# One question to the routing flag instead of one per turn, and straight code for the 48 batches behind it

## The chip, the core and the metric

The kernel runs on one core of one Trainium2 chip. The metric is the device time of one execution in microseconds (us); lower is better. The core has five instruction streams that run side by side and meet only at semaphores: TensorE (PE, matmuls and transposes), VectorE (DVE), ScalarE (ACT), GpSimd (POOL) and SyncE (SP, here only DMA issues). In the rows PEld is TensorE's weight load, and a trailing q (DVEq, PEldq) is an engine's sequencer, which also runs branches and register loads.

## What is computed

`x` holds 64 batches of 512 tokens of 512 numbers. A first layer adds to each token a gated projection of its normalised self and a row picked from 77 scanned context patches. A second layer is a mixture of eight experts with top-2 routing, each expert with a list of bounded length:

```python
x = x + tanh(g_xattn) * xattn(layernorm(x), ctx, lens)      # 64 x 512 tokens
# second layer, on layernorm(x):
CAPACITY = 1024
top_vals, top_ids = top_k(x_flat @ router_w.T + router_b, 2)
for e in range(8):
    tok, slot = nonzero(top_ids == e, size=CAPACITY)         # the first 1024 tokens that chose e
    y = (xin @ W[e]) * silu(xin @ V[e]) @ W_out[e]           # xin = x_flat[tok]
    out = out.at[tok].add(y * w)
```

Only the first 1024 tokens that chose an expert count for it. Once all eight lists are full, no later token can enter one, and the routing of all later batches has no effect on the output.

## The kernel before

The work falls into two stages. `mix` (lines 109 to 942) goes through the 64 batches, computes the first layer, stores it, and beside this routes tokens into the lists (`tokens_dram`). `experts` (from line 945) then runs the eight experts on the lists. The change touches `mix` alone.

In `mix` each engine has its own program, written out by hand, and the engines wait for each other by counting semaphores. Four batches make a turn, 16 turns (0 to 15) make the stage; the four batches of a turn use the four sets of buffers (`x_in`, `c_in`, `x1`, ...). A batch has four tiles of 128 tokens. For a tile, ACT normalises it (`xn`, line 599), TensorE transposes it (`turn_tile`, line 465), ACT and DVE split the transpose in a high and a low part (`xt_hi`, line 605, and `xt_lo`, line 734), TensorE makes twelve matmuls of it (`project`, lines 488 to 490) and two for the context (lines 507 and 508), and DVE adds `x` (`add_tile`, line 741). Once per batch TensorE runs `depool` (lines 474 to 476) for the batch to come; it needs `patch_hi` of ACT and `patch_lo` of POOL (line 392). POOL also computes the inverse roots (lines 388 and 397) and, for a routed batch, issues eight indirect DMAs that enter its tokens in the lists (line 403). TensorE, ACT and DVE have routing steps of their own between these (`route_step`), three batches behind.

Whether a turn still routes is asked at run time. DVE computes `active`: 0 if the shortest list has 1024 entries, else 1 (`raise_flag`, lines 829 to 834, in the last batch of a routed turn). TensorE, ACT, DVE and POOL each load this flag in a register at the start of every turn from 2 on (`value_load`, line 312, an instruction TENSOR_LOAD), branch on it (line 313) and run one of two bodies, the turn with routing or the turn without. Turns 0 and 1 are straight code with routing. Turns 2 to 14 are one loop (`Fori`, line 318) with both bodies in it, the one without routing last; turn 15 follows as straight code with a flag and two bodies of its own. A `hold` at the end of each routed turn but the first makes every engine wait for that turn's flag. SP's program (the loads of `x_in`, `c_in` and `p_in` and the stores of `x1`) has its own loop (line 375), without a flag.

Of the kernel before, what the change touches and what calls it, by code (L numbers as in the profile page):

```python
# [38 lines left out]
GROUP = 4  # L39
# [17 lines left out]
def hold(eng, sem, count, passed):  # L57

    eng.wait_ge(sem, count)
    eng.sem_inc(passed)  # L60
# [48 lines left out]
def mix(nc, io, x1_dram, tokens_dram, shared):  # L109

    MARKS = 13
    with ExitStack() as ctx:
# [147 lines left out]
        passed = sem("passed_mix")  # L260
# [19 lines left out]
        least_ready = sem("least_ready")  # L280
        flag_ready = sem("flag_ready")
# [13 lines left out]
        ]  # L295
        CONSTS = DMA * (len(LOADS) + 2)
        LAST = BATCH // GROUP - 1
        ENTRIES = TOP_K * TPB * DMA
        STEPS = (2 * TPB + 2) + 3 + 9

        def there(row):

            return not isinstance(row, int) or 0 <= row < BATCH

        def turns(eng, turn, after, rest=None):


            turn(0, True, False)
            turn(1, True, False)

            def flagged(body, otherwise):
                flag = eng.value_load(active[0:1, 0:1], min_val=0, max_val=1)
                with eng.If(flag > 0):
                    body()
                with eng.Else():
                    otherwise()

            with eng.Fori(2, LAST) as g:
                flagged(lambda: turn(g, True, False), lambda: turn(g, False, False))
            flagged(lambda: turn(LAST, True, True), lambda: turn(LAST, False, True))  # L320
            flag = eng.value_load(active[0:1, 0:1], min_val=0, max_val=1)
            with eng.If(flag > 0):
                for b in range(BATCH, BATCH + 3):
                    after(b, b % GROUP)
                if rest:
                    rest()

        with nc.Block() as block:

            @block.sync  # L330
            def _(eng):
# [42 lines left out]
                turn(0)  # L374
                with eng.Fori(1, LAST) as g:
                    turn(g)

                eng.wait_ge(w_lo_ready, KC)
                load_quarter(eng, io, shared.weights[:].rearrange("p (m c h) -> p m c h", m=2, c=KC), 0, 0, shared.first_loaded)
                turn(LAST, last=True)  # L380

            @block.gpsimd
            def _(eng):
                def root(b, k):

                    eng.wait_ge(spread_ready, 2 * (b + 1))
                    wait_count(eng, normed, TPB * (b - 1))
                    eng.tensor_tensor(scale[k % 2][:], spread[k % 2][:], half[:], ALU.pow).then_inc(scale_ready, 1)

                def lo_patch(row, k):  # L390
                    eng.wait_ge(patch_hi_ready, row + 1)
                    eng.tensor_tensor(patch_lo[k % 2][:], patch[k % 2][:], patch_hi[k % 2][:].bitcast(F32), ALU.subtract).then_inc(patch_lo_ready, 1)

                def r_root(r, k):
                    eng.wait_ge(r_spread_ready, r + 1)
                    wait_count(eng, r_normed, TPB * (r - 1))
                    eng.tensor_tensor(r_scale[k % 2][:], r_spread[k % 2][:], half[:, 0:TPB], ALU.pow).then_inc(r_scale_ready, 1)

                def enter(r, k):

                    hold(eng, routed, r + 1, passed)
                    for s in range(TOP_K * TPB):
                        eng.indirect_dma_start(
                            tokens_dram, bass.IndirectOffsetOnAxis(slot[k][:, s:s + 1], 0), rows[k][:, s % TPB, :], None,
                            bounds_check=EXPERTS * CAPACITY - 1, oob_is_err=False).then_inc(entered[k], DMA)

                def route_roots(b, k):
                    if there(b - 1):
                        r_root(b - 1, (k - 1) % GROUP)

                def route_enter(b, k):
                    if there(b - 3):
                        enter(b - 3, (k - 3) % GROUP)

                eng.wait_ge(const_set, 4)
                root(0, 0)
                for c in range(KC):
                    eng.wait_ge(w_hi_ready, c + 1)
                    eng.tensor_tensor(w_lo[:, c, :], w_raw[:, c, :], w_hi[:, c, :].bitcast(F32), ALU.subtract).then_inc(w_lo_ready, 1)
                lo_patch(0, 0)  # L420
                root(1, 1)

                def turn(g, routing, last):
                    for k in range(GROUP):
                        b = GROUP * g + k
                        if not (last and k == GROUP - 1):
                            lo_patch(b + 1, (k + 1) % GROUP)
                        if not (last and k >= GROUP - 2):
                            root(b + 2, (k + 2) % GROUP)
                        if routing:  # L430
                            route_roots(b, k)
                            if k == GROUP - 1 and not (isinstance(g, int) and g == 0):
                                for i in range(GROUP):
                                    hold(eng, entered[i], ENTRIES * g, passed)
                            route_enter(b, k)
                    if routing and not (isinstance(g, int) and g == 0):
                        hold(eng, flag_ready, g, passed)

                def after(b, k):
                    route_roots(b, k)  # L440
                    route_enter(b, k)

                def fill_lists():

                    for i in range(GROUP):
                        hold(eng, entered[i], ENTRIES * (BATCH // GROUP), passed)
                    hold(eng, free_ready, 1, passed)
                    for s in range(EXPERTS * ET):
                        eng.indirect_dma_start(
                            tokens_dram, bass.IndirectOffsetOnAxis(free_slot[:, s:s + 1], 0), blank[:], None,  # L450
                            bounds_check=EXPERTS * CAPACITY - 1, oob_is_err=False).then_inc(blanked, DMA)
                    eng.wait_ge(blanked, DMA * EXPERTS * ET)

                turns(eng, turn, after, fill_lists)
                eng.drain()

            @block.tensor
            def _(eng):
# [101 lines left out]
                def turn(g, routing, last):  # L560
                    for k in range(GROUP):
                        b = GROUP * g + k
                        end = last and k == GROUP - 1
                        for t in range(TPB):
                            n = TPB * b + t
                            if not (end and t == TPB - 1):
                                turn_tile(n + 1, (t + 1) % 2)
                            if t == TPB - 1 and not end:
                                depool(b + 1, k + 1)
                            mix_tile(n, b, k, t, lambda: route_step(b, k, t) if routing else None)  # L570
                    if routing and not (isinstance(g, int) and g == 0):
                        hold(eng, flag_ready, g, passed)

                def after(b, k):
                    for t in range(TPB):
# [5 lines left out]
            def _(eng):  # L581
# [48 lines left out]
                def route_step(g, b, k, t):  # L630
                    r = b - 2
                    if there(r):
                        slot_k = (k - 2) % GROUP
                        if t == 0:
                            eng.wait_ge(r_shift_ready, r + 1)
                            if not isinstance(r, int) or r >= GROUP:
                                eng.wait_ge(entered[slot_k], ENTRIES * (g if k >= 2 else g - 1))
                        eng.activation(rows[slot_k][:, t, 0:D], x1[slot_k][:, t, :], ACT.Identity,
# [10 lines left out]
                def turn(g, routing, last):  # L649
                    for k in range(GROUP):  # L650
# [3 lines left out]
                        for t in range(TPB):  # L654
# [12 lines left out]
                                hi_pool(b + 1, nk)  # L667
                            if routing:
                                route_step(g, b, k, t)
                    if routing and not (isinstance(g, int) and g == 0):  # L670
                        hold(eng, flag_ready, g, passed)

                def after(b, k):
                    for t in range(TPB):
# [5 lines left out]
            def _(eng):  # L680
# [148 lines left out]
                def raise_flag(g):  # L829

                    eng.wait_ge(taken_ready, GROUP * g)
                    eng.tensor_reduce(least[:], taken[:], AX_X, ALU.min).then_inc(least_ready, 1)
                    eng.wait_ge(least_ready, g)
                    eng.tensor_scalar(active[:], least[:], float(CAPACITY), None, ALU.is_lt).then_inc(flag_ready, 1)

                def route_step(b, k, t):
# [63 lines left out]
                def turn(g, routing, last):  # L900
                    for k in range(GROUP):
# [3 lines left out]
                        for t in range(TPB):  # L905
# [8 lines left out]
                                patches(b + 1, nk)  # L914
                                onehots(b + 1, g + 1 + (k + 1) // GROUP, nk)
                            if routing:
                                if t == 1 and k == GROUP - 1 and not (isinstance(g, int) and g == 0):
                                    raise_flag(g)
                                route_step(b, k, t)
                            if t == TPB - 1:  # L920
# [2 lines left out]
                                if not end:  # L923
                                    lo_pool(b + 1, nk)
                            add_tile(n, g, k, t)
                    if routing and not (isinstance(g, int) and g == 0):
                        hold(eng, flag_ready, g, passed)

                def after(b, k):
                    for t in range(TPB):  # L930
# [393 lines left out]
```

## Time and profile before

| | us |
|---|---|
| median of 3 runs | 2312.33 |
| lowest and highest run | 2308.57, 2313.53 |
| profiled execution, first to last instruction (its span) | 2307.7 |
| `mix`, from the start to the first transpose of `experts` | 1218.5 |
| TensorE busy, whole span | 2178.0 (94%) |
| mean granted TensorE clock, whole span | 0.969 |

The profiled execution has no time of its own beside its span; the span is 4.6 us under the median and 0.9 us under the lowest run. In the rows further down a number in brackets behind an instruction is the time for which its engine had sat idle before it, with what ended that; "issue" means that the engine waited for nothing that the profile shows as work. The granted clock is 1.00 at TensorE's full 2.4 GHz and 0.50 at 1.2 GHz.

### The profile page before, as it was taken

Reading aid. Unit: us, or ns where it says so; the run is one execution under the profiler, and the core shown is the slowest. Engines: PE = TensorE matmul, PEld = TensorE weight load, DVE = VectorE, ACT = ScalarE, POOL = GpSimd, SP = SyncE. Lnnn points to the kernel's source line nnn. Section 1 sums busy time; section 2 is a strip of 40 time slices with the busy share of each in tenths; the row PEclk is TensorE's granted clock in tenths of the full one; section 3 lists DMA queues with packets and bytes.
Section 4 is the critical chain, followed back from the end, with each engine's and each line's share of the span. In section 5 each row is a group of like instructions: output and inputs, shape, how many; then the busy total and the mean of one; then the engine's idle time right before and its main releaser. Section 6 shows DMA issues by size and latency. Waiting matters only on the chain. (4 is left out here: it accounts for less than half of the span.)

```text
span 2307.7 us, 32235 instructions
## 1 busy us (share of the span) xinstructions
PE 2178.0 (94%) x10461; PEld 1798.3 (78%) x10461; DVE 1178.6 (51%) x2596; ACT 833.1 (36%) x1353; POOL 422.3 (18%) x391
## 2 busy tenths in 40 slices
PE   6999998889888898888998999999999999999998
PEld 4888887778777787777887888888888888888887
DVE  7888786556555565555654334243333424333341
ACT  3566564344334443434443313132231313223130
POOL 2155544111111111111110020111102020110202
PEclk8999999999999999999999999999999999999999
DMA  4466534353333533344335142233214223321301
GB/s 134 133 239 233 195 106 131 131 173 130 130 130 130 173 130 130 131 139 164 130 118 169 60 133 74 96 100 105 91 60 131 73 95 100 104 91 63 128 28 55
DMA packets 161907, 280.85 MB, mean 122 GB/s; under 512 B 23439, under 2 KB 61647, under 8 KB 161775
## 3 DMA queue, kind: packets, MB, share of 16 engines
q1 hardware_dynamic: 140164, 227.09, 30.5%
q0 software_dynamic: 18560, 50.63, 6.3%
q10 hardware_dynamic: 3051, 1.73, 0.3%
q8 instruction: 39, 0.64, 0.1%
q14 instruction: 93, 0.76, 0.1%
HBM read 178.39 MB, written 111.64 MB: 126 GB/s over the span
## 5 line engine op out<-in xcount | busy, mean ns | idle before, releaser
L488 PE MATMUL ps_o<-w_hi,xt_hi 128*128 128x512 f32 x1024 | 433.9, 424 | 86.5 <-issue 86.5
L490 PE MATMUL ps_o<-w_hi,xt_lo 128*128 128x512 f32 x1024 | 410.5, 401 | 0.0
L489 PE MATMUL ps_o<-w_lo,xt_hi 128*128 128x512 f32 x1024 | 410.5, 401 | 0.0
L605 ACT ACTIVATE xt_hi<-ps_t 128x512 fp32r<-128x512 f32 x256 | 152.5, 596 | 455.6 <-PE ps_t L465 455.6
L488 PEld LDWEIGHTS ps_o<-w_hi,xt_hi 128*128 128x128 f32 x1024 | 198.9, 194 | 125.4 <-issue 88.7
L741 DVE SCALAR_TENSOR_TENSOR x<-ps_o,gate,x_in 128x512 f32<-128x512 f32 x256 | 191.7, 749 | 192.3 <-PE ps_o L508 192.0
L734 DVE TENSOR_TENSOR xt_lo<-ps_t,xt_hi 128x512 fp32r<-128x512 f32 x256 | 176.8, 691 | 193.7 <-issue 122.0
L1268 DVE TENSOR_TENSOR prod<-ps_a,silu 128x512 f32<-128x512 f32 x128 | 88.5, 692 | 301.8 <-PE ps_a L1119 280.3
L490 PEld LDWEIGHTS ps_o<-w_hi,xt_lo 128*128 128x128 f32 x1024 | 198.5, 194 | 45.4
L1076 POOL DMA_INDIRECT out_x<-new,this_ids x64 | 68.3, 1067 | 873.2 <-DVE new L1279 873.2
L489 PEld LDWEIGHTS ps_o<-w_lo,xt_hi 128*128 128x128 f32 x1024 | 200.2, 196 | 34.9
L1210 ACT ACTIVATE h_hi<-prod 128x512 fp32r<-128x512 f32 x128 | 80.9, 632 | 370.1 <-DVE prod L1268 370.1
L599 ACT ACTIVATE xn<-x_in,shift,scale 128x512 f32<-128x512 f32 x256 | 206.4, 806 | 2.5 <-DVE shift L714 2.5
L1117 PE MATMUL ps_y<-o_hi,h_hi 128*128 128x512 f32 x512 | 205.0, 400 | 0.0
L1117 PE MATMUL ps_g<-t_hi,wv_hi 128*128 128x512 f32 x512 | 200.3, 391 | 1.5 <-DVE t_lo L1230 1.5
L1119 PE MATMUL ps_y<-o_hi,h_lo 128*128 128x512 f32 x512 | 200.2, 391 | 0.0
L1119 PE MATMUL ps_g<-t_hi,wv_lo 128*128 128x512 f32 x512 | 199.9, 390 | 0.0
L1118 PE MATMUL ps_g<-t_lo,wv_hi 128*128 128x512 f32 x512 | 199.8, 390 | 0.0
L1118 PE MATMUL ps_y<-o_lo,h_hi 128*128 128x512 f32 x512 | 199.4, 389 | 0.0
L1118 PE MATMUL ps_a<-t_lo,wv_hi 128*128 128x512 f32 x512 | 199.3, 389 | 0.0
L1117 PE MATMUL ps_a<-t_hi,wv_hi 128*128 128x512 f32 x512 | 199.3, 389 | 0.0
L1119 PE MATMUL ps_a<-t_hi,wv_lo 128*128 128x512 f32 x512 | 199.3, 389 | 0.0
(132 smaller groups left out, 3459.0 us busy)
## 6 DMA issues: line engine op xcount, KB each, us to landing
x_in<-in_x SPq DMA_DIRECT2D x64, 1024.0 KB
out_x<-x SPq DMA_DIRECT2D x63, 1024.0 KB, 5.3
c_in<-in_ctx SPq DMA_DIRECT2D x64, 308.0 KB
tok<-tokens_dram SPq DMA_DIRECT2D x64, 256.0 KB, 2.8
o_raw<-in_W_out SPq DMA_DIRECT2D x64, 256.0 KB, 4.5
weights<-in_W SPq DMA_DIRECT2D x16, 512.0 KB, 3.9
weights<-in_V SPq DMA_DIRECT2D x16, 512.0 KB, 5.6
wv_raw<-in_W SPq DMA_DIRECT2D x16, 512.0 KB, 3.8
```

The source lines that it names most:

```text
L488: eng.matmul(ps_o[j][:], xt_hi[j][:, own], w_hi[:, c, :], start=c == 0, stop=False)
L489: eng.matmul(ps_o[j][:], xt_hi[j][:, own], w_lo[:, c, :], start=False, stop=False)
L490: eng.matmul(ps_o[j][:], xt_lo[j][:, own], w_hi[:, c, :], start=False, stop=False)
L599: eng.activation(xn[t % 2][:], x_in[k][:, t, :], ACT.Identity, bias=shift[k % 2][:, t:t + 1], scale=scale[k % 2][:, t:t + 1]).then_inc(nor ...
L605: eng.activation(xt_hi[j][:], ps_t[j][:], ACT.Copy).then_inc(hi_ready, 1)
L734: eng.tensor_tensor(xt_lo[j][:], ps_t[j][:], xt_hi[j][:].bitcast(F32), ALU.subtract).then_inc(lo_ready, 1)
L741: eng.scalar_tensor_tensor(x1[k][:, t, :], ps_o[t % 2][:], gate[:], x_in[k][:, t, :], ALU.mult, ALU.add).then_inc(x1_ready, 1)
L1117: eng.matmul(out, s_hi, m_hi, start=first, stop=False)
L1118: eng.matmul(out, s_hi, m_lo, start=False, stop=False)
L1119: return eng.matmul(out, s_lo, m_hi, start=False, stop=last)
L1210: eng.activation(h_hi[:, h, s * HALF:(s + 1) * HALF], prod[s][:], ACT.Copy).then_inc(h_hi_ready, 1)
L1268: eng.tensor_tensor(prod[s][:], ps_a[s][:], silu[s][:], ALU.mult).then_inc(prod_ready, 1)
```

## The change

The flag is raised once, in turn 3, after the lists of the first twelve batches are counted. Turns 0 to 3 are straight code with routing. Then each of the four engines loads the flag once. If it is 1, the old scheme runs from turn 4 on (a loop with a flag per turn, and turn 15 behind it). If it is 0, turns 4 to 15 run as straight code without routing and without any flag.

```diff
+        ROUTED = 4
+        def judged(g):
+            return not isinstance(g, int) or g >= ROUTED - 1
         def turns(eng, turn, after, rest=None):
-            turn(0, True, False)
-            turn(1, True, False)
+            for g in range(ROUTED):
+                turn(g, True, False)
             def flagged(body, otherwise):
                 flag = eng.value_load(active[0:1, 0:1], min_val=0, max_val=1)
...
-            with eng.Fori(2, LAST) as g:
-                flagged(lambda: turn(g, True, False), lambda: turn(g, False, False))
-            flagged(lambda: turn(LAST, True, True), lambda: turn(LAST, False, True))
+            def still_open():
+                with eng.Fori(ROUTED, LAST) as g:
+                    flagged(lambda: turn(g, True, False), lambda: turn(g, False, False))
+                flagged(lambda: turn(LAST, True, True), lambda: turn(LAST, False, True))
+            def all_full():
+                for g in range(ROUTED, LAST):
+                    turn(g, False, False)
+                turn(LAST, False, True)
+            flagged(still_open, all_full)
...
-                    if routing and not (isinstance(g, int) and g == 0):
-                        hold(eng, flag_ready, g, passed)
+                    if routing and judged(g):
+                        hold(eng, flag_ready, g - ROUTED + 2, passed)
...
-                                if t == 1 and k == GROUP - 1 and not (isinstance(g, int) and g == 0):
+                                if t == 1 and k == GROUP - 1 and judged(g):
                                     raise_flag(g)
```

The `hold` is changed in the same way on all four engines. SP's program and the whole of `experts` stay as they are.

DVE at the end of a turn without routing, in the kernel before: the last `add_tile` of the turn, then the loop's branch back (line 318); the flag that follows here is that of turn 15, in the loop the same three rows stand at the body's start.

```order
L730 TENSOR_TENSOR pool_lo<-ps_d,pool_hi 78x512
L741 SCALAR_TENSOR_TENSOR x_3<-ps_o,gate,x_in 128x512
L315 UNCONDITIONAL_BRANCH
L318 REGISTER_ALU
L318 COMPARE_AND_BRANCH
L312 TENSOR_LOAD active
L312 ISA x2
L313 COMPARE_AND_BRANCH
L734 TENSOR_TENSOR xt_lo<-ps_t,xt_hi 128x512
```

The same place on DVE in the changed kernel, between turns 4 and 5 of the straight code:

```order
L745 TENSOR_TENSOR pool_lo<-ps_d,pool_hi 78x512
L756 SCALAR_TENSOR_TENSOR x_3<-ps_o,gate,x_in 128x512
L749 TENSOR_TENSOR xt_lo<-ps_t,xt_hi 128x512
L713 BN_STATS tile_stats<-x_in 128x6
L729 SCALAR_TENSOR_TENSOR shift<-moments,scale 128x4
```

The three branches and the flag's load between `add_tile` and the next `xt_lo` are gone. (Lines of the changed kernel lie 15 further down.)

TensorE in the changed kernel at the end of turn 3, where the one flag is asked; the branch on line 318 goes to the straight code if the flag is 0, and the rows behind it are the start of the loop for open lists:

```order
L523 MATMUL ps_o<-pool_lo,onehot 128x512
L317 TENSOR_LOAD active
L317 ISA x2
L318 COMPARE_AND_BRANCH
L325 UNCONDITIONAL_BRANCH
L317 TENSOR_LOAD active
L317 ISA x2
```

And the place to which that branch goes, behind the whole loop and its turn 15:

```order
L523 MATMUL ps_o<-pool_lo,onehot 128x512
L320 UNCONDITIONAL_BRANCH
L480 MATMUL ps_t<-eye,xn 128x128 x4
L503 MATMUL ps_o<-w_hi,xt_hi 128x512
L504 MATMUL ps_o<-w_lo,xt_hi 128x512
```

Of TensorE's rows some 1200 lie between the two places (in the kernel before, the branch in the loop passed over one routed turn's some 350), and on DVE some 610. TensorE, ACT, DVE and POOL all take this one jump.

## Rows read from the trace of the kernel before

**Rows 1.** The page's first line.

```profile
span 2307.7 us, 32235 instructions
```

**Rows 2.** Waits, 370 to 1100 us: who <- for what: us, times, longest us.

```profile
DVE xt_lo L734 <- issue: 114.8, 11, 10.8
...
PE ps_o L488 <- issue: 86.5, 11, 8.8
```

**Rows 3.** Timeline around turn 7's start: start us, us, engine, line, instruction [idle before].

```profile
590.55 0.69 DVE L734 TENSOR_TENSOR xt_lo<-ps_t,xt_hi 128x512 fp32r<-128x512 f32 x1 [10.32 <-issue]
...
591.34 0.77 PE L488 MATMUL ps_o<-w_hi,xt_hi 128*128 128x512 f32 x1 [7.80 <-issue]
```

**Rows 4.** A stretch around it: us, busy PE, PEld, DVE, ACT, POOL, PEclk, DMA, GB/s.

```profile
586.00:596.20 10.20, 4.86 (x12) 3.83 (x13) 4.36 (x8) 1.81 (x3) 1.27 (x1) 0.50 0.31 109
```

**Rows 5.** Timeline of PE, `depool` of batches that follow each other inside turns 5 and 7.

```profile
473.13 0.47 PE L474 MATMUL ps_d<-patch_hi,decay_hi 78*78 78x512 f32 x1
...
488.40 0.47 PE L474 MATMUL ps_d<-patch_hi,decay_hi 78*78 78x512 f32 x1
...
616.26 0.48 PE L474 MATMUL ps_d<-patch_hi,decay_hi 78*78 78x512 f32 x1
...
631.58 0.48 PE L474 MATMUL ps_d<-patch_hi,decay_hi 78*78 78x512 f32 x1
```

**Rows 6.** Timeline of PE, first matmul of turns 4, 5 and 15.

```profile
365.25 0.48 PE L488 MATMUL ps_o<-w_hi,xt_hi 128*128 128x512 f32 x1
...
438.14 0.47 PE L488 MATMUL ps_o<-w_hi,xt_hi 128*128 128x512 f32 x1
...
1153.81 0.47 PE L488 MATMUL ps_o<-w_hi,xt_hi 128*128 128x512 f32 x1
```

**Rows 7.** Timeline of PE, `depool` in turns 2 and 3: two in turn 2, one in turn 3.

```profile
252.29 0.47 PE L474 MATMUL ps_d<-patch_hi,decay_hi 78*78 78x512 f32 x1
...
273.04 0.47 PE L474 MATMUL ps_d<-patch_hi,decay_hi 78*78 78x512 f32 x1
...
297.35 0.47 PE L474 MATMUL ps_d<-patch_hi,decay_hi 78*78 78x512 f32 x1
```

**Rows 8.** Flag branch before turn 15 (source line 313), then timeline of PE and DVE.

```profile
L313 PEldq COMPARE_BRANCH  x1: 3838/3838/3838, 1149.4 to 1149.4; - x1
...
1153.43 0.63 PE L465 MATMUL ps_t<-eye,xn 128*128 128x128 f32 x4 [0.74 <-issue]
...
1156.34 0.69 DVE L734 TENSOR_TENSOR xt_lo<-ps_t,xt_hi 128x512 fp32r<-128x512 f32 x1 [2.86 <-issue]
...
1164.80 0.47 PE L474 MATMUL ps_d<-patch_hi,decay_hi 78*78 78x512 f32 x1
...
1180.12 0.47 PE L474 MATMUL ps_d<-patch_hi,decay_hi 78*78 78x512 f32 x1
```

**Rows 9.** Timeline of POOL at the end of turn 3 and the start of turn 4.

```profile
367.66 1.04 POOL L403 DMA_INDIRECT tokens_dram<-rows,slot  x1 [0.19 <-issue]
...
376.68 0.97 POOL L403 DMA_INDIRECT tokens_dram<-rows,slot  x1 [0.30 <-issue]
379.94 1.28 POOL L392 TENSOR_TENSOR patch_lo<-patch,patch_hi 78x512 fp32r<-78x512 f32 x1 [2.30 <-ACT patch_hi L593]
```

**Rows 10.** Turn 1 (straight code with routing): its stretch, then its code fetches: packets, MB.

```profile
112.70:195.70 83.00, 83.00 (x515) 71.74 (x514) 67.89 (x257) 50.10 (x84) 45.74 (x45) 1.00 0.65 224
...
q8 instruction: 4, 0.07, 0.3%
```

**Rows 11.** One batch inside turn 7 as a stretch.

```profile
621.40:636.70 15.30, 15.30 (x77) 12.56 (x76) 10.49 (x22) 7.34 (x14) 2.46 (x2) 1.00 0.49 163
```

**Rows 12.** Groups of instructions: the flag's writes (ns min/median/max, first and last), the entries.

```profile
L834 DVE TENSOR_SCALAR active<-least x3: 154/154/155, 182.4 to 351.9; 128x1 int32<-128x1 f32 x3
...
L403 POOL DMA_INDIRECT tokens_dram<-rows,slot x104 | 105.5, 1014 | 30.2 <-issue 30.2
```

**Rows 13.** Timeline of DVE, its first tile in turn 4 behind the flag.

```profile
377.19 0.69 DVE L734 TENSOR_TENSOR xt_lo<-ps_t,xt_hi 128x512 fp32r<-128x512 f32 x1 [10.81 <-issue]
```

More of the change, by code:

```diff
@@ L570, in turn @@
                             mix_tile(n, b, k, t, lambda: route_step(b, k, t) if routing else None)
-                    if routing and not (isinstance(g, int) and g == 0):
-                        hold(eng, flag_ready, g, passed)
+                    if routing and judged(g):
+                        hold(eng, flag_ready, g - ROUTED + 2, passed)
                 def after(b, k):
@@ L669, in turn @@
                                 route_step(g, b, k, t)
-                    if routing and not (isinstance(g, int) and g == 0):
-                        hold(eng, flag_ready, g, passed)
+                    if routing and judged(g):
+                        hold(eng, flag_ready, g - ROUTED + 2, passed)
                 def after(b, k):
@@ L832, in raise_flag @@
                     eng.tensor_reduce(least[:], taken[:], AX_X, ALU.min).then_inc(least_ready, 1)
-                    eng.wait_ge(least_ready, g)
+                    eng.wait_ge(least_ready, g - ROUTED + 2)
                     eng.tensor_scalar(active[:], least[:], float(CAPACITY), None, ALU.is_lt).then_inc(flag_ready, 1)
@@ L925, in turn @@
                             add_tile(n, g, k, t)
-                    if routing and not (isinstance(g, int) and g == 0):
-                        hold(eng, flag_ready, g, passed)
+                    if routing and judged(g):
+                        hold(eng, flag_ready, g - ROUTED + 2, passed)
                 def after(b, k):
```

## The prediction, made before the changed kernel ran

> **What bounds the kernel now.** I read the waits first, then the timeline around one turn's end, then the stretches for the clock, and last the spacing of an instruction that occurs once per batch. The span is 2307.7 us [rows 1]. In `experts` nothing is changed; the prediction is about the turns of `mix`. The list of waits from 370 to 1100 us has two large entries that name no work of another engine: DVE sits idle 114.8 us before `xt_lo` in 11 places, and TensorE 86.5 us before its first high matmul in 11 places [rows 2]. Eleven is the number of turns 4 to 14 that the loop runs without routing. The timeline of one of them shows the order of events: DVE, 10.32 us idle, starts the split of the turn's second tile at 590.55, and TensorE, 7.80 us idle, starts on that tile at 591.34 [rows 3]. So DVE is late first and TensorE waits for it. What DVE does in this time is no work: branch back, load the flag, branch to the body without routing. The row of the clock adds a second cost: from 586.0 to 596.2 us the granted clock was 0.50 (1.2 GHz), with TensorE idle ahead of it and in its first half and busy for 4.86 us of it [rows 4]; later in the same turn it was 1.00 again [rows 11]. Half of 4.86 is 2.4 us lost.
>
> What a turn costs without these two is read from `depool`, once per batch: inside a turn the spacing is 488.40 - 473.13 = 15.27 us or 631.58 - 616.26 = 15.32 us [rows 5], with TensorE busy for all of it at clock 1.00 [rows 11]. All batch spacings inside turns 4 to 14 (33 of them) lie at one of the two values; I take 15.30, so 61.2 us per turn. TensorE bounds the batch; DVE has 10.5 of its 15.3 us busy and DMA is busy for half of them [rows 11].
>
> **The change part by part.**
>
> *Loop ends of turns 4 to 14.* From turn 4's first matmul at 365.25 to turn 15's at 1153.81 are 788.6 us for 11 turns [rows 6], 71.7 each. At 44 x 15.30 = 673.2 us the excess is 115.4 us, 10.5 per turn: 7.8 of gap, 2.4 of half clock and a little of the flag before turn 15. In straight code DVE's next `xt_lo` follows `add_tile` with no branch, so all of it goes, if straight code comes in without waits. Two stretches say that it does. Turn 1 is straight code with more instructions per us than these turns have: TensorE is busy for 83.00 of 83.00 us while four blocks of its code are fetched (q8; in 0.07 MB) and DMA runs at 224 GB/s [rows 10]. Turn 15 is straight code without routing, and its batches stand 1180.12 - 1164.80 = 15.32 us apart [rows 8]. What was hidden under the gap: the loads of a batch must now land at an unbroken 15.3 us per batch. DMA is busy half of that time [rows 11], the load of a set of buffers is issued one whole batch before DVE first reads the set, and in turn 1 DMA was busy 0.65 of the time without any wait of TensorE [rows 10]; I cost it at nothing. If that cover failed, the price would end at batches of 20.75 us [rows 7], the spacing at which routed batches carry the same loads and the list entries too.
>
> The Trainium skill (Runtime: NRT & Kernel Launch, "Instruction fetch mechanics") says that an engine's code is streamed ahead in order, so that long straight code is mostly free, and that a taken branch to code outside the small window stops the engine until it is fetched. The trace agrees on both: no gap in turn 1, and a DVE gap at each loop turn. The same rule speaks against the change in one place, the new jump, which I price next from rows.
>
> *Turns 2 and 3.* They leave the loop too, with two of the three flags. Between turn 2 and turn 3 the spacing of `depool` is 297.35 - 273.04 = 24.31 us against 273.04 - 252.29 = 20.75 for a routed batch [rows 7]. That is 3.6 us gained. The entry from turn 1 into turn 2 shows no excess. The two `raise_flag` pairs on DVE (0.15 us per instruction [rows 12]) and the dropped register arithmetic lie beside TensorE's work: nothing.
>
> *The one new flag and jump, after turn 3.* This is the unknown. The nearest row is the flag before turn 15, which is also asked once in straight code and also jumps to code not yet fetched. There TensorE's branch took 3.84 us, of which 0.74 show as a gap, since matmuls already queued covered the rest, and DVE was idle for 2.86 us [rows 8]. The `depool` that follows came at 1164.80, 10.99 after turn 15's first matmul [rows 6, 8]; TensorE lost 0.9 us. This is the lower bound. The upper bound is the flag of turn 4 itself, with 10.81 us of idle DVE [rows 13]: turn 4 takes 438.14 - 365.25 = 72.9 us [rows 6] against 61.2, 11.7 lost. The branch back is part of that gap and is gone now, so the upper bound is surely too high; about midway between the two, some 7 us of idle DVE, TensorE would lose 5 us and a few more if the clock dips.
>
> I take a value near the lower end, because the place is like turn 15's: straight code ahead of it, one flag, one forward jump. One thing differs. Behind turn 3 POOL still has eight list entries to issue, one per 1.28 us, and ends the last at 376.68 + 0.97 = 377.65; only then can it run `patch_lo`, 1.28 us [rows 9]. In the kernel before this lay under the 10.81 us. Now `depool` wants it at 365.25 + 10.99 = 376.24 and gets it at about 379.0, some 2.8 us late (I take POOL's own jump to lie beside the entries, which its sequencer hands over ahead of their issue). TensorE's 0.9 and DVE's 2.86 lie inside this. So POOL is late next, and the transition costs 2.8 us.
>
> *The sum.* 115.4 + 3.6 - 2.8 = 116.2 us. Against the profiled span: 2307.7 - 116.2 = 2191.5. That span is 4.6 us under the median of the runs (2312.33), and what lies around it is not touched: 2196.1 us.
>
> **The rivals.**
>
> *The jump stays as slow as in the loop.* For it: DVE took 10.3 us in each of eleven cases, far more than the 2.86 of turn 15, and what makes the two differ is not in the rows. Against: two of the three waits in it belong to the loop. Price: 5 to 11.7 us in place of 2.8, so 2198 to 2205 us.
>
> *Straight code waits at some of its refills.* For it: the 48 batches are code that no engine has run before, where the loop was fetched once by TensorE, ACT and POOL; and the DMA queues that bring it are filled with loads at the same time. Against: turns 1 and 15. Price: 0.9 us, as at the jump before turn 15, for each refill that isn't covered; about three of TensorE's per turn are 2.8 x 11 = 31 us, so 2227.
>
> *Slower than before.* The mechanism: code isn't fetched ahead in the long block, and both TensorE and DVE stop at each new block. It decides from the point where a turn loses more than its present 10.5 us. With a DVE stop like the present one (10.3) and three TensorE stops that show 0.9 each, a turn loses 13.0, 2.5 more than now; 11 x 2.5 = 28, less the 3.6 of turns 2 and 3, plus the jump's 2.8: 2339 us. Against it stands all of turn 1.
>
> *The flag is still 1 after turn 3.* Then the old loop runs from turn 4 on, and only turn 2's end is gained: 2312.3 - 3.6 = 2309 us, no change. Against: `active` is written three times, last at 351.9, and 104 list entries are issued [rows 12], 8 for each of 13 batches, all before turn 4 in steps; so the third flag, on twelve batches, was already 0. It is the same flag on the same data.
>
> **How the numbers follow.** Forecast (2196, with 2189 to 2201 around it for the batch of 15.27, a jump of 0.9 to 5 us and the scatter of the runs, -3.8 to +1.2): 0.74. Slow jump (2198 to 2205): 0.12. Refills that wait (2200 to 2240): 0.10, a third of it under 2208. Slower (2339): 0.02. Flag still 1 (2309): 0.02. The low end is 2312.3 - 119.0 + 0.9 for the cheapest jump, less 1.3 for batches of 15.27, less 3.8 of scatter: 2189. The high end is the slow jump with the scatter and a little of the refills, 2208. About 0.1 is left outside. A measurement of this kernel can tell some 0.2%, 4.6 us, from no change. Faster by more than that: 0.96, within it 0.02, slower 0.02.
>
> **What would show each step.** In the changed profile the entries "issue" before `xt_lo` and before TensorE's first high matmul should shrink from eleven places to one or two. `depool` should stand 15.27 to 15.32 us apart for all batches of turns 4 to 15, also across the turns, and 20.75 from batch 4 to 15. The granted clock should be 1.00 from turn 1 to the end of `mix`. At the start of turn 4 one gap should be left, TensorE's own of about 1 us and then one before `depool` that POOL's `patch_lo` ends; a DVE gap over 5 us there, with a clock of 0.50 behind it, would be the slow jump. The number of code fetches should rise on q8 and q14, without gaps at them. Spacings of 16 to 18 us that come back in a rhythm of code blocks would prove the refills; a loop with eleven gaps would prove that the flag was 1; a wait for `x_in` or `c_in` would show that the loads had been hidden by the gaps.

## The result and the profile after

| | before | changed |
|---|---|---|
| median, us | 2311.12 (4 runs) | 2196.01 (4 runs) |
| lowest to highest run, us | 2308.57 to 2313.53 | 2194.82 to 2197.21 |
| span of the profiled execution, us | 2307.7 | 2193.0 |

The changed kernel takes 0.950 of the time before (95% interval 0.9486 to 0.9513), and the median lies 0.1 us from the predicted 2196.1. That it is so close is luck: the forecast was a span of 2191.5 us plus 4.6, and the span measured 2193.0, with 3.0 from there to the median. On the page of the changed kernel the first line, TensorE's line, the granted clock in 40 slices and the two queues that fetch code:

```profile
span 2193.0 us, 30597 instructions
...
PE 2153.1 (98%) x10461; PEld 1781.6 (81%) x10461; DVE 1175.6 (54%) x2592; ACT 834.7 (38%) x1353; POOL 419.6 (19%) x391
...
PEclk8999999999999999999999999999999999999999
...
q8 instruction: 64, 1.05, 0.2%
q14 instruction: 50, 0.41, 0.1%
```

The same number of matmuls keeps TensorE busy for 24.9 us less than before (2178.0): that fits the work that ran at half clock at the turns' ends before [rows 4]. The waits of DVE and TensorE marked "issue" from 355 to 1075 us, which before had eleven places each [rows 2]:

```profile
DVE xt_lo L749 <- issue: 3.3, 1, 3.3
...
PE ps_t L480 <- issue: 1.4, 1, 1.4
...
PE ps_d L489 <- issue: 0.9, 1, 0.9
```

One place is left, the start of turn 4 behind the one jump. The timeline of TensorE, with the first matmul of turns 4 and 15 (line 503) and `depool` (line 489) in turns 2 and 3, at the start of turn 4 and across the step from turn 4 to turn 5 (420.63 is the last `depool` in turn 4, 435.98 the first in turn 5):

```profile
272.28 0.47 PE L489 MATMUL ps_d<-patch_hi,decay_hi 78*78 78x512 f32 x1
...
293.03 0.47 PE L489 MATMUL ps_d<-patch_hi,decay_hi 78*78 78x512 f32 x1
...
355.28 0.47 PE L489 MATMUL ps_d<-patch_hi,decay_hi 78*78 78x512 f32 x1
...
362.18 0.63 PE L480 MATMUL ps_t<-eye,xn 128*128 128x128 f32 x4 [1.44 <-issue]
362.56 0.48 PE L503 MATMUL ps_o<-w_hi,xt_hi 128*128 128x512 f32 x1
...
374.66 0.43 PE L489 MATMUL ps_d<-patch_hi,decay_hi 78*78 78x512 f32 x1 [0.87 <-issue]
...
420.63 0.47 PE L489 MATMUL ps_d<-patch_hi,decay_hi 78*78 78x512 f32 x1
...
435.98 0.47 PE L489 MATMUL ps_d<-patch_hi,decay_hi 78*78 78x512 f32 x1
...
1038.58 0.47 PE L503 MATMUL ps_o<-w_hi,xt_hi 128*128 128x512 f32 x1
```

Between turns 2 and 3 the spacing is the 20.75 us of any routed batch, where it was 24.31 [rows 7]. Turns 4 to 14 take 1038.58 - 362.56 = 676.0 us where they took 788.6 [rows 6]. Across the step to turn 5 the spacing is 435.98 - 420.63 = 15.35 us, and after the first batch of turn 4 TensorE has no idle time in them, as turn 5's stretch shows (columns as in [rows 4]):

```profile
424.98:486.34 61.36, 61.36 (x304) 50.41 (x301) 41.94 (x89) 29.40 (x48) 9.82 (x8) 1.00 0.49 163
```

At the start of turn 4 are two short gaps. The second ends just behind POOL's `patch_lo`, which runs from 373.27 for 1.29 us; DVE's own gap lies earlier. POOL's and DVE's timeline there:

```profile
365.29 0.69 DVE L749 TENSOR_TENSOR xt_lo<-ps_t,xt_hi 128x512 fp32r<-128x512 f32 x1 [3.31 <-issue]
```

```profile
373.27 1.29 POOL L407 TENSOR_TENSOR patch_lo<-patch,patch_hi 78x512 fp32r<-78x512 f32 x1
```

The account closes: 788.6 - 11 x 61.36 = 113.6 us from the turns, 3.6 from the end of turn 2, less 2.7 for the start of turn 4 (the tiles with the two gaps last 6.50 and 5.51 us where their like last 4.88 and 4.45), together 114.5; the spans differ by 114.7. Two parts that the change does not touch nearly cancel: in this execution what lies ahead of turn 2 is 0.8 us shorter, and `experts` 0.5 us longer.

### The profile page after: what moved, and what is told of

It reads as the page before. It is cut to its first block and busy times, and to the rows that moved or that the text cites. A ratio compares the mean times of both kernels' runs of the same rounds, so it can differ in the third digit from the quotient of the medians.

```text
span 2193.0 us, 30597 instructions
## 1 busy us (share of the span) xinstructions
PE 2153.1 (98%) x10461; PEld 1781.6 (81%) x10461; DVE 1175.6 (54%) x2592; ACT 834.7 (38%) x1353; POOL 419.6 (19%) x391
## 5 line engine op out<-in xcount | busy, mean ns | idle before, releaser
L503 PE MATMUL ps_o<-w_hi,xt_hi 128*128 128x512 f32 x1024 | 424.4, 414 | 0.0
L505 PE MATMUL ps_o<-w_hi,xt_lo 128*128 128x512 f32 x1024 | 403.2, 394 | 0.0
L504 PE MATMUL ps_o<-w_lo,xt_hi 128*128 128x512 f32 x1024 | 400.1, 391 | 0.0
L505 PEld LDWEIGHTS ps_o<-w_hi,xt_lo 128*128 128x128 f32 x1024 | 192.6, 188 | 44.3
L504 PEld LDWEIGHTS ps_o<-w_lo,xt_hi 128*128 128x128 f32 x1024 | 194.3, 190 | 34.0
L503 PEld LDWEIGHTS ps_o<-w_hi,xt_hi 128*128 128x128 f32 x1024 | 193.3, 189 | 34.7
```

Source lines behind the costliest of these rows:

```text
L503: eng.matmul(ps_o[j][:], xt_hi[j][:, own], w_hi[:, c, :], start=c == 0, stop=False)
L504: eng.matmul(ps_o[j][:], xt_hi[j][:, own], w_lo[:, c, :], start=False, stop=False)
L505: eng.matmul(ps_o[j][:], xt_lo[j][:, own], w_hi[:, c, :], start=False, stop=False)
```

## Experiments

**DVE alone in straight code.** TensorE, ACT and POOL keep the loop and the flag per turn of the kernel before, DVE has the changed order.

The line of DVE; what `straight` does in `turns` is left out here:

```diff
-                turns(eng, turn, after, free_slots)
+                turns(eng, turn, after, free_slots, straight=True)
```

> Theory: at a turn's end only DVE has to wait for code, and TensorE, ACT and POOL lose next to nothing by their own loop, flag and branches. Then with DVE alone in straight code behind turn 3 (the other three keep the loop and the flag per turn) nearly all of the gain comes: 2198 to 2206 us, the rest over the changed kernel's 2196 being TensorE's first passes of its loop (2 to 4 us) and the flag per turn. Rival: the loop and the flag cost on each engine, or on TensorE itself: 2250 us or more.

Measured: 2202.17 us, 0.953 of before (0.9514 to 0.9543). DVE's wait, and the last `depool` of turn 6 with the first of turn 7, across a turn's end that the three others pass in their loop:

```profile
DVE xt_lo L743 <- issue: 2.6, 1, 2.6
```

```profile
551.42 0.47 PE L483 MATMUL ps_d<-patch_hi,decay_hi 78*78 78x512 f32 x1
...
566.74 0.47 PE L483 MATMUL ps_d<-patch_hi,decay_hi 78*78 78x512 f32 x1
```

566.74 - 551.42 = 15.32 us. DVE alone carries 108 us of the gain (2310.25 - 2202.17, the kernel before in the same rounds), of 115 for all four engines. The loops of the others, flags included, cost nothing here once they have run round once; before that they do, above all at the end of turn 2, where `depool` stands 26.61 us apart in place of the changed kernel's 20.75.

**DVE alone in the loop.** The other half of the change: `straight=True` for TensorE, ACT and POOL, DVE as before.

> The other half: DVE alone keeps the loop with a flag per turn, TensorE, ACT and POOL are straight behind turn 3. Theory (DVE's wait is the whole cost): no more than TensorE's own 2 to 4 us at the end of turn 2 are gained, 2305 to 2312 us, with eleven gaps of about 10 us before xt_lo as before. Rival (the loop costs on each engine): 2200 to 2260 us.

Measured: 2314.08 us, 1.0013 of before (1.0004 to 1.0022). The waits from 355 to 1090 us, marked "issue":

```profile
DVE xt_lo L743 <- issue: 105.5, 10, 12.1
...
PE ps_o L497 <- issue: 79.0, 10, 8.2
```

Nothing is gained: the time is 2 us above the range I had given. The 2 to 4 us that I had given to TensorE at the end of turn 2 didn't come either: the spacing there is 25.80 us, as DVE's loop stops it there too. With the run before, this settles that the wait at the ends of turns 4 to 14 was DVE's.

**Straight code, but the flag per turn.**

```diff
-            with eng.Fori(2, LAST) as g:
+            for g in range(2, LAST):
                 flagged(lambda: turn(g, True, False), lambda: turn(g, False, False))
```

> All turns straight, but the flag is still asked at the start of each turn from 2 to 15 on all four engines, with both bodies behind it. Each turn so has the flag's load and one forward jump, but no branch back. Theory (a jump in straight code costs as before turn 15, 0.9 us of TensorE; loading the flag is nearly free): 2196 + 11 x 0.9 + 2 to 4 for turns 2 and 3 = 2204 to 2216 us, DVE idle for about 3 us at each turn. Rival 1 (the question to the flag is the cost): 2300 us or more. Rival 2 (a jump over one routed turn costs DVE 6.5 us wherever it stands, as in the loop): TensorE loses 4 to 7 us per turn, 2245 to 2280 us.

Measured: 2211.48 us, 0.957 of before (0.9554 to 0.9583). The waits, and DVE's first tile of turn 5:

```profile
DVE xt_lo L734 <- issue: 30.5, 11, 3.0
```

```profile
441.16 0.69 DVE L734 TENSOR_TENSOR xt_lo<-ps_t,xt_hi 128x512 fp32r<-128x512 f32 x1 [2.69 <-issue]
```

Asking the flag is cheap. A single forward jump over a routed turn, the flag's load included, costs DVE 2.8 us (30.5 / 11), and TensorE hides most of it: it loses some 0.6 us per turn. In the loop of the kernel before the same jump held DVE for more than twice as long. Its sequencer at the step to turn 7 (the loop's branch, the instruction that follows it, the flag's branch), ahead of the tile at 590.55 [rows 3]:

```profile
L318 DVEq COMPARE_BRANCH  x1: 56/56/56, 579.6 to 579.6; - x1
L318 DVEq MOVE  x1: 36/36/36, 582.3 to 582.3; - x1
```

```profile
L313 DVEq COMPARE_BRANCH  x1: 56/56/56, 583.9 to 583.9; - x1
```

The branch back takes 2.7 us (579.6 to 582.3), the flag's load and what belongs to it 1.6, and the flag's branch 6.6 (583.9 to 590.55).

The time lies in the range that I had given partly by luck. Of some 15 us over the changed kernel about 11 stand at the ends of turns 2 and 3, where I had expected 2 to 4: `depool` stands 26.12 and 25.03 us apart there, in the changed kernel 20.75 and 19.38. Behind turn 3 TensorE has two jumps 4.1 us apart, which take its sequencer 3.3 and 4.5 us, and it idles for 5.7 us.

**A loop without the flag.** The changed kernel, with turns 4 to 14 as a loop whose body is the turn without routing alone.

```diff
             def all_full():
-                for g in range(ROUTED, LAST):
+                with eng.Fori(ROUTED, LAST) as g:
                     turn(g, False, False)
```

> The changed kernel, but turns 4 to 14 behind the one flag are a loop with the body without routing alone; no flag in it, a branch back per turn. Theory (DVE waits only for code that is no longer at hand; this body of some 110 rows is short enough to stay): no gap at the branch back, 2196 to 2199 us, the same as the changed kernel within 0.2%. Rival (each branch back costs DVE some 3 us whatever the body's length, as the first of the two stops in the kernel before): TensorE loses 0.5 to 1.5 us per turn, 2202 to 2213 us.

Measured: 2198.59 us, 0.9515 of before (0.9502 to 0.9528); the changed kernel's interval overlaps. DVE's one wait marked "issue" (it is at the one jump), its branch back (ns), and its first tile behind one:

```profile
DVE xt_lo L749 <- issue: 3.0, 1, 3.0
```

```profile
L331 DVEq COMPARE_BRANCH  x11: 50/56/63, 425.8 to 1038.6; - x11
```

```profile
426.81 0.69 DVE L749 TENSOR_TENSOR xt_lo<-ps_t,xt_hi 128x512 fp32r<-128x512 f32 x1 [0.32 <-ACT xt_hi L620]
```

The branch back of this short body is free: the tile behind it starts 0.32 us after DVE's last work, when ACT is ready. So what counts is not the branch, and not straight code as such, but whether the code at the target is at hand. The list of DMA queues says the same for the stretch from 430 to 1030 us. In the kernel before:

```profile
q14 instruction: 44, 0.36, 0.2%
q8 instruction: 3, 0.05, 0.0%
```

In the changed kernel:

```profile
q8 instruction: 24, 0.39, 0.3%
q14 instruction: 14, 0.11, 0.1%
```

In the run with DVE alone in straight code:

```profile
q14 instruction: 7, 0.06, 0.0%
q8 instruction: 1, 0.02, 0.0%
```

In the loop without the flag neither queue fetched anything in that stretch: all four engines ran from what they held. Before, blocks were fetched on q14 again and again, 44 in the 8.4 turns of that stretch. With DVE alone taken out of the loop 7 are left, so nearly all of the 44 were DVE's. The changed kernel fetches 38 blocks of new code on both queues, and nobody waits for them.

**The two bodies swapped.** The kernel before, with the body without routing first.

```diff
-                with eng.If(flag > 0):
-                    body()
+                with eng.If(flag < 1):
+                    otherwise()
                 with eng.Else():
-                    otherwise()
+                    body()
```

> The kernel before, with the two bodies of the loop swapped: the body without routing first, the routed one behind it. In turns 4 to 14 the flag's branch then falls through into the first body, and at its end one jump leads over the routed body to the loop's branch back: again two jumps, now one right behind the other. Theory (DVE's code has to be fetched at each jump, and a second jump close behind the first pays 6 us and more where a lone one pays about 3): DVE idle for 8 to 11 us per turn as before, 2290 to 2315 us. Rival (the 6.5 us hang on the flag's own branch, or on the place of the second body): the flag's branch is free and two jumps at 2.8 to 3.4 us are left, DVE idle for about 6 us per turn, TensorE losing 3 to 6: 2235 to 2270 us.

Measured: 2318.3 us, 1.004 of before (1.0024 to 1.0055). DVE's two jumps at the end of turn 5 (the jump over the routed body, then the loop's branch with the instruction that follows it, then the first tile):

```profile
L313 DVEq COMPARE_BRANCH  x1: 53/53/53, 509.4 to 509.4; - x1
```

```profile
L318 DVEq COMPARE_BRANCH  x1: 63/63/63, 512.3 to 512.3; - x1
L318 DVEq MOVE  x1: 36/36/36, 520.0 to 520.0; - x1
```

```profile
520.90 0.69 DVE L734 TENSOR_TENSOR xt_lo<-ps_t,xt_hi 128x512 fp32r<-128x512 f32 x1 [10.74 <-issue]
```

The first jump costs 2.9 us (509.4 to 512.3), the second, right behind it, 7.7 (512.3 to 520.0). Now the branch back is the dear one and the flag's branch is free (it starts at 520.7, the tile at 520.90), so neither place is dear by itself. The time came out 3 us above the range I had given.

**The two jumps apart.** The changed kernel, but DVE alone (`halfway`) runs a loop with a body of the old length, the flag and the routed turn standing halfway through the turn.

```diff
+                if halfway:
+                    with eng.Fori(ROUTED, LAST) as g:
+                        turn(g, False, False, lambda: flagged(lambda: turn(g, True, False), lambda: None))
+                else:
...
                     for k in range(GROUP):
+                        if middle and k == GROUP // 2:
+                            middle()
```

> The changed kernel, but DVE alone runs turns 4 to 14 as a loop with a body as long as in the kernel before: the routed turn stands in the middle of it, behind a flag that DVE loads and branches on halfway through the turn. So DVE has the same two jumps per turn over the same kind of distance, but about 30 us apart. Theory (a lone jump costs some 3 us, only a second one close behind is dear): two idle times of about 3 us per turn, TensorE losing 0.4 to 0.9 at each, 2205 to 2217 us. Rival (a jump in a loop of this length costs DVE 6.5 us wherever it stands): TensorE loses 4 us or more at one of them, 2240 us or more.

Measured: 2205.31 us, 0.954 of before (0.9529 to 0.9559). The waits, and DVE's tiles behind the flag and behind the branch back:

```profile
DVE xt_lo L753 <- issue: 54.1, 21, 3.1
...
PE ps_o L507 <- issue: 3.5, 11, 0.5
```

```profile
460.60 0.69 DVE L753 TENSOR_TENSOR xt_lo<-ps_t,xt_hi 128x512 fp32r<-128x512 f32 x1 [2.89 <-issue]
...
491.22 0.69 DVE L753 TENSOR_TENSOR xt_lo<-ps_t,xt_hi 128x512 fp32r<-128x512 f32 x1 [2.25 <-issue]
```

The same two jumps per turn, some 30 us apart, cost DVE 2.6 us each and TensorE next to nothing. The branch back over this long body stops DVE for 2.25 us here, and the one over the short body of the loop without the flag didn't: what differs is the length of the body, with the routed turn and the flag in it. The old 10.3 us were two such jumps 4.3 us apart, with the flag's load between them.

**POOL later.** The changed kernel with 4.6 us of extra work on POOL behind its last list entries.

```diff
+                    if isinstance(g, int) and g == ROUTED - 1:
+                        for i in range(4):
+                            eng.tensor_tensor(idle_work[i][:], half[:], half[:], ALU.pow)
```

> The changed kernel with four more small power operations (1.2 us each, into tiles that nothing reads) on POOL, right behind its last list entries of turn 3; so its first patch_lo of turn 4 comes 4.8 us later. Theory (after the one jump TensorE's depool waits for POOL): TensorE stands idle about 5 us longer before that depool, depool's spacing there goes from 19.4 to about 24 us, and the time rises by 4.8 us or, if the clock dips behind the gap, by up to 8: 2200 to 2204 us. Rival (POOL's entries lie beside other work there, and the spacing is TensorE's own jump): the spacing stays at 19 to 20 us and the time at 2196.

Measured: 2201.7 us, 0.952 of before (0.9507 to 0.9536). `depool` of turn 4, 24.1 us behind the one before it:

```profile
380.34 0.68 PE L493 MATMUL ps_d<-patch_hi,decay_hi 78*78 78x512 f32 x1 [5.51 <-issue]
```

TensorE's gap grows from 0.87 to 5.51 us, by the 4.6 that POOL got. In this execution and in that of the changed kernel above, POOL is what this `depool` waits for.

**The patch before the entries.** POOL's last eight entries of turn 3 moved behind the first `patch_lo` of turn 4.

```diff
...
+                        if isinstance(g, int) and g == ROUTED and k == 0 and not routing:
+                            lo_patch(b + 1, (k + 1) % GROUP)
+                            enter(GROUP * ROUTED - 4, 0)
...
-                            route_enter(b, k)
+                            if not (isinstance(g, int) and g == ROUTED - 1 and k == GROUP - 1):
+                                route_enter(b, k)
...
```

> The changed kernel, with POOL's last eight list entries of turn 3 moved behind the first patch_lo of turn 4. Theory (after the one jump POOL's entries are what depool waits for): TensorE's idle time of 0.87 us before the first depool of turn 4 goes, and the spacing of depool there falls from 19.4 to about 18.5 us; TensorE's own gap at the jump, 1.4 us, stays. The time falls by 0.9 us, 2195 us, not to be told from the changed kernel's. Rival (that depool waits for its context patch from DVE and ACT, which come late from DVE's jump): no change of the spacing.

Measured: 2193.76 us (2192.85 to 2197.94), 0.9495 of before (0.9482 to 0.9508): not to be told from the changed kernel. TensorE at the start of turn 4, and a stretch behind it:

```profile
364.96 0.63 PE L486 MATMUL ps_t<-eye,xn 128*128 128x128 f32 x4 [1.76 <-issue]
...
377.90 0.48 PE L495 MATMUL ps_d<-patch_hi,decay_hi 78*78 78x512 f32 x1
```

```profile
366.10:369.40 3.30, 3.30 (x9) 2.58 (x8) 2.31 (x5) 2.12 (x5) 0.00 (x0) 0.50 0.99 286
```

The gap before `depool` is gone, but the spacing did not fall to 18.5 us; it is 20.2. TensorE's own gap was 0.3 us longer in this execution and the clock behind it went to 0.50. The changed kernel in the execution with such a gap, shown last, has no gap before `depool` either. So the run is inconclusive on the 0.9 us.

**Full lists first.** The straight code stands directly behind the flag, the code for open lists behind that, jumped over once at the end of `mix`; the last question to the flag is asked in the open branch alone, and POOL's order is that of the run before.

```diff
...
-            flagged(still_open, all_full)
...
+            with eng.If(flag < 1):
+                all_full()
+            with eng.Else():
+                still_open()
+                ask_again()
...
```

> A version meant to be better: the straight code for full lists stands right behind the flag, so that the branch falls through into it, and the code for open lists is jumped over once at the end of mix, where the last question to the flag is left out; POOL's last entries of turn 3 come behind patch_lo. Theory: the wait for code at the start of turn 4 goes on all engines (depool's spacing there 16.7 to 17.2 us in place of 19.4), 2.5 us less, and 0 to 3 us come back at the end of mix, where DVE is last and now jumps: 2193 to 2197 us. Rival (the wait at turn 4's start is the load of the flag, not the jump): spacing of 19 us as before, 2196 to 2199 us.

Measured: 2195.1 us (2192.6 to 2196.04), 0.9489 of before (0.9476 to 0.9502). `depool` around the start of turn 4, and the first transpose of `experts`:

```profile
358.43 0.47 PE L502 MATMUL ps_d<-patch_hi,decay_hi 78*78 78x512 f32 x1
...
375.07 0.48 PE L502 MATMUL ps_d<-patch_hi,decay_hi 78*78 78x512 f32 x1
...
1104.23 1.12 PE L1139 MATMUL e_ps_t<-eye,tok 128*128 128x128 f32 x4 [6.08 <-DMA tok<-tokens_dram]
```

The spacing is 16.64 us with no gap: what TensorE lost there came from the jump, and from POOL's entries under it, and the load of the flag, which is still made, is free. At the end of `mix` the gap before `experts` is 6.08 us, where the changed kernel has 4.71, so about half is given back. 0.7 us under the changed kernel in the same rounds is less than this measurement can tell.

**The changed kernel again,** in the same rounds as the runs "POOL later" and "Full lists first".

> The changed kernel once more, on the same chip and in the same rounds as the two others, as their reference: 2196 us, with depool 19 to 20 us apart at the start of turn 4.

Measured: 2195.77 us (2195.29 to 2197.58), 0.9497 of before (0.9484 to 0.951). TensorE at the start of turn 4, and two stretches:

```profile
362.79 0.63 PE L480 MATMUL ps_t<-eye,xn 128*128 128x128 f32 x4 [1.83 <-issue]
...
375.75 0.47 PE L489 MATMUL ps_d<-patch_hi,decay_hi 78*78 78x512 f32 x1
```

```profile
364.10:367.40 3.30, 3.30 (x10) 2.53 (x9) 2.07 (x5) 1.72 (x4) 2.39 (x4) 0.50 1.00 285
360.90:364.00 3.10, 1.27 (x9) 1.12 (x9) 1.29 (x3) 0.55 (x2) 2.79 (x3) 1.00 0.26 86
```

Here TensorE's own gap is 1.83 us, the clock dips behind it, and `depool` finds `patch_lo` ready (done at 374.72): no gap before it, and the spacing is 20.25, a little over the 19 to 20 that I had expected.

## Why the prediction came out right, and where its steps missed

- *DVE is late first, and what stops it is code.* Right, and shown: with DVE alone straight nearly all of the gain came, with DVE alone in the loop none; a loop whose code stays at hand has no stop and fetches nothing, and one of the old length has.
- *Straight code comes in without waits.* Right. 24 blocks on q8 were fetched from 430 to 1030 us and TensorE had no gap. Turn 1 and turn 15 of the kernel before were the evidence that counted.
- *The turns' excess, 115.4 us.* Measured 113.6. The term was over-sized by 1.8 because the batches stand 15.34 us apart, just outside the 15.27 to 15.32 that I had read. In other executions here (the loop without the flag, and nearly so the changed kernel's second) they stand 15.32 apart; why 0.02 us more is open.
- *End of turn 2, 3.6 us.* As measured. But I had left open whose it was. TensorE is stopped there with the loops of TensorE, ACT and POOL alone (26.61 us) and with DVE's alone (25.80), so taking out one of the two gains nothing; the 2 to 4 us that I had expected of the run with DVE alone in the loop were wrong. Why either alone costs more than both together (24.31) is open.
- *The jump behind turn 3, 2.8 us.* The step held in one of two executions of the changed kernel. In the first the size was right, 2.7 us, and POOL was last before `depool`, which the later POOL confirms; DVE idled 3.3 us (2.86 expected). But TensorE's own jump cost it 1.6 us and not 0.9. In the second its gap was a little longer, the clock dipped, TensorE itself was last and POOL was hidden; the cost was 3.6 us (20.25 - 16.64). The loop without the flag and the jumps apart, which have the same start of turn 4, went the second way too (gaps of 1.70 and 1.69 us, spacings of 20.11 and 20.12). So that 2.8 came out is in part luck: I had let TensorE's share lie inside POOL's, and it can be the larger one.
- *The slow jump as a rival.* It didn't happen, and its cause is now known in part: a jump to code that isn't at hand costs DVE 2.2 to 3.3 us, a second one within 5 us behind it 6.6 to 7.7. Behind turn 3 there is only one. Why a second one is dearer was not tried.
- *More code fetches on q8 and q14.* Wrong for q14: the page has 50 where it had 93. DVE's repeated fetches of its loop were more than the new straight code needs on that queue: from 430 to 1030 us 44 against 14.
- *Where a jump is dear.* Behind the branch back over DVE's short body the next tile started after 0.32 us, with ACT the last; behind the one over its long body DVE idled for 2.25 us. The Trainium skill (Runtime: NRT & Kernel Launch, "Instruction fetch mechanics") says that code is fetched ahead in order and that a taken branch to code outside the window stops the engine until it is fetched. The runs agree with that. The 7.7 us of a second jump right behind the first are more than they explain.

## What to carry to other kernels

In a loop with branches, look at the gaps marked "issue" at the loop's ends and ask which engine's body is too long to stay at hand; here that engine, DVE, alone decided, and the engines behind it only passed its wait on. Unrolling is one cure, a short loop body another that needs no extra code and measured nearly the same here (2198.59 and 2196.01 us, with overlapping intervals); if two jumps to far code are needed, keep them apart, and let the common case fall through. When a stop is removed, look for what had been hidden under it, such as POOL's list entries here.

## What the runs showed of the hardware that I had not expected

- Two jumps close together cost DVE far more than two apart: 2.9 + 7.7 us in one place, 2.6 us each some 30 us apart.
- TensorE's granted clock went from 1.00 to 0.50 behind idle gaps of 1.69, 1.70, 1.76 and 1.83 us at the start of turn 4 (the jumps apart, the loop without the flag, the patch before the entries, the changed kernel again), and stayed at 1.00 behind gaps of 1.44 and 1.55 us at the same place (the changed kernel, POOL later).
- In the loop without the flag no code was fetched for 600 us, on any engine.
